# Attention scores of a batch over four row groups at once, with the order around them rearranged

## The diff under test

The two halves of a batch's scores become one block that steps over all four row groups. On every engine the order in `body` is rearranged to go with it: batch 1's scores come before the v product, the transposes of x̂ (and their modulation) use the first score bank and come ahead of the q, k transposes, the first transposes for the MLP come in the middle of stage 2, the high part of the second MLP weight moves from the middle of stage 2 to its end, and on VectorE the statistics, the normalisation for the MLP and the low halves change places.

```diff
@@ -267,14 +267,14 @@
             act.dma_start(col[:, :], cols).then_inc(l_col, 16)
             act.dma_start(wada[:, :, 2 * C:4 * C], wada_in[:, :, 2 * C:4 * C]).then_inc(l_ada, 16)
 
-            def modulate(at, n, t, ready):
+            def modulate(at, n, t, ready, bank=b_t):
 
                 t.wait(act, at)
                 for k in range(KT):
                     for b in range(2):
                         one_b = bass.ds(at.times(2, b), 1)
                         half = slice(b * P, (b + 1) * P)
-                        last = nc.scalar.activation(xm[:, k, half], b_t[:, k * TOK + b * P:k * TOK + (b + 1) * P], ACT.Identity,
+                        last = nc.scalar.activation(xm[:, k, half], bank[:, k * TOK + b * P:k * TOK + (b + 1) * P], ACT.Identity,
                                                     scale=mod[:, 2 * n, k, one_b], bias=mod[:, 2 * n + 1, k, one_b])
                 last.then_inc(ready.sem, 1)
 
@@ -333,48 +333,42 @@
 
             def body(at, general, stage):
 
-                after = at.ahead(1)
-                exps(at, 0, 0, general)
+                after, before = at.ahead(1), at.ahead(-1)
+                for half in range(2):
+                    exps(at, 0, half, general)
                 if stage < 3:
                     for b in range(2):
                         squares(after, b)
-                if 0 < stage < 3:
-                    o_high(at.ahead(-1), 1)
-                exps(at, 0, 1, general)
+                exps(at, 1, 0, general)
+                if stage > 0:
+                    o_high(before, 1)
+                exps(at, 1, 1, general)
                 if stage < 3:
                     v_out(after)
-                else:
-                    o_high(at.ahead(-1), 1)
                 values_out(at, 0)
-                if stage == 1:
-                    modulate(at.ahead(2), 0, t_done, xm_ready)
+                if stage < 2:
+                    modulate(at.ahead(2), 0, t_done, xm_ready, b_s[0])
                 elif stage == 2:
-                    act.wait_ge(l_fc2, 16)
-                    nc.scalar.activation(w2_hi[:, :, :], w2_raw, ACT.Copy).then_inc(s_w2hi, 1)
-                exps(at, 1, 0, general)
-                if stage == 1:
+                    modulate(zero(), 1, m_t, m_xm, b_s[0])
+                if stage < 3:
                     qk_high(after, 0)
-                exps(at, 1, 1, general)
-                o_high(at, 0)
-                if stage in (0, 2):
-                    qk_high(after, 0)
-                if stage == 0:
-                    modulate(at.ahead(2), 0, t_done, xm_ready)
-                if stage < 3:
+                    o_high(at, 0)
                     qk_high(after, 1)
                 else:
-                    gelus(zero(), (0, 1))
+                    gelus(zero(), (0,))
+                    o_high(at, 0)
+                    gelus(zero(), (1, 2))
                 values_out(at, 1)
                 if stage == 3:
-                    gelus(zero(), (2,))
+                    gelus(zero(), (3,))
                     modulate(zero(1), 1, m_t, m_xm)
-                    gelus(zero(), (3,))
                     o_high(at, 1)
                 if stage == 0:
                     act.wait_ge(l_fc1, 16)
                     nc.scalar.activation(w1_hi[:, :, :], w1_raw[:, :, :], ACT.Copy).then_inc(s_w1hi, 1)
                 if stage == 2:
-                    modulate(zero(), 1, m_t, m_xm)
+                    act.wait_ge(l_fc2, 16)
+                    nc.scalar.activation(w2_hi[:, :, :], w2_raw, ACT.Copy).then_inc(s_w2hi, 1)
 
             def phase1(general):
                 body(zero(), general, 0)
@@ -479,17 +473,15 @@
                     sub(w1_lo[:, :, :], w1_raw[:, :, :], w1_hi[:, :, :]).then_inc(s_w1lo, 1)
                 if general:
                     maxima(at, 0)
+                    maxima(at, 1)
                 if stage == 0:
                     pool.wait_ge(s_rstd1, 1)
                     normalise(at.ahead(2))
                 if stage < 3:
                     v_pad(at.ahead(1), 0)
-                if general:
-                    maxima(at, 1)
+                    v_pad(at.ahead(1), 1)
                 if stage > 0:
                     residual(at.ahead(-1), 0, y_ready, g_ready, x1_ready)
-                if stage < 3:
-                    v_pad(at.ahead(1), 1)
                 if stage == 2:
                     pool.wait_ge(s_w2hi, 1)
                     sub(w2_lo[:, :, :], w2_raw, w2_hi[:, :, :]).then_inc(s_w2lo, 1)
@@ -723,48 +715,44 @@
             def body(at, general, stage):
 
                 after, before = at.ahead(1), at.ahead(-1)
-                if 1 <= stage < 3:
-                    x1_ready.wait(dve, at.ahead(-2))
-                    link(stats(at.ahead(-2), 1))
                 if general:
                     soft_general(at, 0, 0)
+                    soft_general(at, 0, 1)
                 if stage == 3:
                     split_xm(zero(), m_xm, m_hi, m_lo)
                 if stage > 0:
                     divide(before, 1)
+                if stage < 3:
+                    norm_sums(after, 0)
+                if 1 <= stage < 3:
+                    x1_ready.wait(dve, at.ahead(-2))
+                    link(stats(at.ahead(-2), 1))
+                if stage < 3:
+                    sums = norm_sums(after, 1)
                 if general:
-                    soft_general(at, 0, 1)
-                if stage < 3:
-                    norm_sums(after, 0)
-                    sums = norm_sums(after, 1)
+                    soft_general(at, 1, 0)
                 if stage > 0:
                     o_low(before, 1)
+                if general:
+                    soft_general(at, 1, 1)
                 if stage < 3:
 
                     factors = {0: (0, 4, 8), 0.5: (0, 8, B), 2: (1, 0, 2 * (NPAIR - 3))}.get(stage)
                     norms(sums, factors, s_rstd1 if stage < 1 else None)
                     for b in range(2):
                         qk_norm(after, b)
-                divide(at, 0)
-                if 0 < stage < 2:
-                    split_xm(at.ahead(2), xm_ready, xm_hi_ready, xm_lo_ready)
-                elif stage == 2:
+                if stage == 2:
                     normalise2(zero())
                 elif stage == 3:
                     normalise2(zero(1))
-                if general:
-                    soft_general(at, 1, 0)
-                if 0 < stage < 2:
+                divide(at, 0)
+                if stage < 2:
+                    split_xm(at.ahead(2), xm_ready, xm_hi_ready, xm_lo_ready)
+                o_low(at, 0)
+                if stage < 3:
                     qk_low(after, 0)
-                if general:
-                    soft_general(at, 1, 1)
-                o_low(at, 0)
                 if stage > 0:
                     proj_out(before)
-                if stage in (0, 2):
-                    qk_low(after, 0)
-                if stage == 0:
-                    split_xm(at.ahead(2), xm_ready, xm_hi_ready, xm_lo_ready)
                 if stage < 3:
                     qk_low(after, 1)
 
@@ -928,14 +916,14 @@
 
         @block.tensor
         def _(pe):
-            def transposes(at, ready, done, bank_free=None):
+            def transposes(at, ready, done, bank_free=None, bank=b_t):
 
                 ready.wait(pe, at)
                 if bank_free:
                     bank_free[0].wait(pe, bank_free[1])
                 for b in range(2):
                     for k in range(KT):
-                        last = nc.tensor.transpose(b_t[:, k * TOK + b * P:k * TOK + (b + 1) * P],
+                        last = nc.tensor.transpose(bank[:, k * TOK + b * P:k * TOK + (b + 1) * P],
                                                    xhat[:, b, k * P:(k + 1) * P], ident)
                 last.then_inc(done.sem, 1)
 
@@ -979,17 +967,15 @@
                     last = nc.tensor.transpose(b_qk[b][:, n * P:(n + 1) * P], qkn[:, b, n * P:(n + 1) * P], ident)
                 last.then_inc(qkt_done.sem, 1)
 
-            def scores(at, b, half, general, first):
-
-                if half == 0:
-                    qk_ready.wait(pe, at, b + 1)
-                quads = (2 * half, 2 * half + 1)
+            def scores(at, b, general, first):
+
+                qk_ready.wait(pe, at, b + 1)
                 if b or not first:
-                    (masked if general else p_ready).wait(pe, at if b else at.ahead(-1), QUADS * (1 - b) + quads[1] + 1)
+                    (masked if general else p_ready).wait(pe, at if b else at.ahead(-1), QUADS * (1 - b) + QUADS)
                 ts = slice(b * P, (b + 1) * P)
                 for t in range(KT):
                     for n, (k_part, q_part) in enumerate(((kn_hi, qm_hi), (kn_hi, qm_lo), (kn_lo, qm_hi))):
-                        for r in quads:
+                        for r in range(QUADS):
                             rows32 = slice(32 * r, 32 * r + 32)
```

(89 more changed lines are left out.)

## The program it belongs to

```python
x = x + attn(_ln(x) * (scale1 + 1.0) + shift1) * gamma1
h = _gelu_tanh((_ln(x) * (scale2 + 1.0) + shift2) @ Wfc1.T + bfc1)
x = x + (h @ Wfc2.T + bfc2) * gamma2

def attn(xin):
    q, k, v = split(xin @ Wqkv.T + qkv_bias)           # 16 heads of 16 channels
    qn = q / norm(q) * exp(min(scale_mul_log, log(100)))
    kn = k / norm(k)
    p = softmax(einsum("bhqd,bhkd->bhqk", qn, kn) + attn_bias)
    o = einsum("bhqk,bhkd->bhqd", p, v)
    return o @ Wproj.T + bproj
```

## Baseline

| what | value |
|---|---|
| median of three runs | 267.34 us |
| the profiled execution: its time is among the runs of 267.13 to 270.38 us; its span | 266.5 us |
| busy: TensorE / VectorE / ScalarE / GpSimd | 237.0 / 187.3 / 136.8 / 99.7 us |
| from 102.3 to 118.5 us (one turn of the loop), busy: TensorE / VectorE / ScalarE | 15.74 / 12.05 / 11.28 us |
| from 151.0 to 166.5 us (last pair), busy: TensorE; granted clock | 9.90 us; 0.78 |
| GpSimd's subtract for the low part of the second MLP weight | starts at 153.14, takes 4.68 us |
| TensorE idle before the first q, k transposes of the first `body`, until VectorE's norms | 3.77 us |

### One profiled run, no edit

One profiled execution on the slowest core, in us unless ns is written; L12 is line 12 of the kernel. 1 busy time (PEld: TensorE's weight loads), 2 busy tenths in 40 slices (PEclk: granted clock), 3 DMA queues, 4 the chain that ended last, 5 costly groups with the idle time before them and its releaser, 6 DMA issues.

```text
span 266.5 us, 6150 instructions
## 1 busy us (share of the span) xinstructions
PE 237.0 (89%) x2230; PEld 207.0 (78%) x2230; DVE 187.3 (70%) x497; ACT 136.8 (51%) x305; POOL 99.7 (37%) x86
## 2 busy tenths in 40 slices
PE   2885595998999999999999929999999999999994
PEld 2465464767878787777868729999999999999994
DVE  4679826689788676876868781666994649966566
ACT  2422535578759586684857923855334352424310
POOL 1123000492530616225141460326608163351744
PEclk9996589599999999999999968999999999999999
DMA  6991087005000000000000000000010110101012
GB/s 223 343 370 41 12 344 290 0 4 157 2 0 1 0 0 0 0 0 0 0 0 0 2 0 2 1 2 0 4 39 0 39 39 0 39 0 39 4 39 79
DMA packets 8501, 14.12 MB, mean 53 GB/s; under 512 B 640, under 2 KB 6528, under 8 KB 7968
## 3 DMA queue, kind: packets, MB, share of 16 engines
q1 hardware_dynamic: 8064, 13.32, 14.3%
q10 hardware_dynamic: 416, 0.55, 0.6%
HBM read 11.73 MB, written 2.13 MB: 52 GB/s over the span
## 4 chain that ended last, share of the span: by engine, by line
PE 65%; DVE 15%; ACT 8%; issue 5%; DMA 3%; SPq 1%; ACTq 0%; DVEq 0%
PE bank L948 47%; PE bank L994 5%; PE bank L1009 5%; ACT wada L310 3%; DMA mask_t<-in_maskT 3%; PE bank L938 2%; DVE xm_lo L650 2%; PE bank L966 2%; PE bank L1017 2%; ACT xm L277 2%; PE bank L1023 2%; DVE qkn L672 1%; DVE n L654 1%; PE bank L979 1%; ACT qm_hi L298 1%
## 5 line engine op out<-in xcount | busy, mean ns | idle before, releaser
L330 ACT ACTIVATE prob<-bank,col 128x256 f32<-128x256 f32 x64 | 26.8, 474 | 45.1 <-PE bank L948 45.1
L948 PE MATMUL bank<-xm_hi,w_hi 128*128 128x256 f32 x128 | 37.2, 291 | 5.6 <-DVE xm_lo L650 5.6
L431 POOL TENSOR_TENSOR hid_lo<-prob,hid_hi 128x512 fp32r<-128x512 f32 x16 | 20.9, 1321 | 46.3 <-DVE hid_hi L862 46.3
L460 POOL TENSOR_TENSOR wq_raw<-wq_raw,gam 128x512 f32<-128x512 f32 x15 | 20.0, 1336 | 47.6 <-DVE wq_raw L705 47.6
L948 PE MATMUL bank<-xm_lo,w_hi 128*128 128x256 f32 x128 | 36.6, 286 | 0.0
L948 PE MATMUL bank<-xm_hi,w_lo 128*128 128x256 f32 x128 | 36.6, 286 | 0.0
L948 PE MATMUL bank<-w_hi,hid_hi 128*128 128x256 f32 x128 | 36.2, 283 | 0.0
L948 PE MATMUL bank<-w_hi,hid_lo 128*128 128x256 f32 x128 | 35.8, 279 | 0.0
L948 PE MATMUL bank<-w_lo,hid_hi 128*128 128x256 f32 x128 | 35.8, 279 | 0.0
L948 PEld LDWEIGHTS bank<-xm_hi,w_hi 128*128 128x128 f32 x128 | 24.8, 194 | 6.0 <-issue 6.0
L948 PE MATMUL bank<-wq_hi,xm_hi 128*128 128x512 f32 (+1 forms) x64 | 24.5, 384 | 2.2 <-DVE xm_lo L650 1.7
(11 more groups left out here) (124 smaller groups left out, 603.5 us busy)
## 6 DMA issues: line engine op xcount, KB each, us to landing
gam<-gammas_scratch SPq DMA_DIRECT2D x4, 1024.0 KB, 8.0
out<-xs SPq DMA_DIRECT2D x7, 256.0 KB, 2.2
xs<-in_x SPq DMA_DIRECT2D x3, 512.0 KB, 9.7
wada<-in_wadaT SPq DMA_DIRECT2D x2, 512.0 KB, 7.7
w_raw<-in_wfc1T SPq DMA_DIRECT2D x1, 1024.0 KB, 10.2
w_raw<-in_wfc2T SPq DMA_DIRECT2D x1, 1024.0 KB, 5.5
row<-in_rows SPq DMA_DIRECT2D x1, 520.0 KB, 8.3
xs<-in_x SPq DMA_DIRECT2D x2, 256.0 KB, 4.9
```

The lines of the kernel that those rows point to most:

```text
L330: last = nc.scalar.activation(hid[:, n, :], b_h[u][:, t * TOK:(t + 1) * TOK], ACT.Gelu_apprx_tanh, bias=col[:, COL_B1 + n:COL_B1 + n + 1])
L431: return nc.gpsimd.tensor_tensor(dst, whole, hi.bitcast(f32), ALU.subtract)
L460: nc.gpsimd.tensor_tensor(yg[:, :, :], yb[:, :, :], gam[:, two, g, :], ALU.mult).then_inc(gated.sem, 1)
L948: last = nc.tensor.matmul(dst, a, w, start=start and n == 0, stop=stop and n == len(steps) - 1)
```

## Expected

TensorE was taken to bound phase 1, then a chain through VectorE after the change; 267.3 - 2.3 + 1.8 + 2.8 - 6 = 263.6 us, range 257.5 to 268.5 us.

## Measured

Run time went up by 1.8%.

The changed kernel takes 274.34 us (median of four runs, 272.45 to 277.3) against 268.86 us for the kernel before (four runs, 267.13 to 270.75): ratio 1.018, interval 1.009 to 1.027. It is slower, outside the range of 257.5 to 268.5 us. The profiled execution took 274.48 us, with a span of 272.7 us.

The account below looks back on a forecast made before the run.

Parts of the forecast that it names:

- A batch's scores take 0.9 us instead of 1.8: Phase 1 on TensorE: four row groups run side by side, 1.8 us less work per pair, 14 us for eight pairs.
- A turn becomes bound by a chain through VectorE, at 15.7 us: Loop turn: o_high, o_low and norms delay the q, k transposes to about 11.2 us; 0.45 us less per turn.
- The waits of about 1.5 us in each turn leave the clock alone: Loop turns on TensorE: the sum of 263.6 us counted no loss from a lower granted clock behind the new waits.
- the strongest way to slower: Loop turns: new waits of 1.5 us lower the clock, about 2 us in each of five, 273 us; over 2% slower 0.07.
- The first pair loses 1.8 us: First pair: transposes of the next x wait for GpSimd's normalisation ahead of the q, k transposes, 1.8 us lost.
- The last pair but one loses 2.8 us: Stage 2: TensorE waits about 4 us for the MLP's normalised x, costing 2.8 us with the slower clock after it.
- The last pair gains 6 us: Last pair: the 5.57 us wait and slow matmuls behind it go; new waits for ScalarE leave about 6 us gain.
- - 2.3 (second pair and turns): Second pair and loop turns: 0.45 us less per turn through the VectorE chain, 2.3 us over five turns.

Follow-up runs that it names:

- a second kernel with the same turns: The changed kernel with the MLP's first transposes and the first pair's transposes of the next x put back at their old places: 272.64 us, ratio 1.015.
- a third: The changed kernel with the MLP's first transposes, their normalisation and modulation put back at the end of the last pair but one: 277.28 us, ratio 1.032.

## Looking back

### Why the prediction was wrong

The forecast was 263.6 us, a small gain; the kernel became slower, 274.3 us against 268.9 (1.018, interval 1.009 to 1.027).

The main cause of the slowdown is TensorE's granted clock. Before, batch 1's scores stood behind batch 0's values, where they filled the time that VectorE needs for the q, k norms. The change moves them ahead and halves them, so TensorE now stands idle ahead of the q, k transposes or of the transposes that come before them: 1.85 us in each loop turn (none before), 2.6 in the second pair (0.7 before), 4.3 in the last pair but one (0.3 before, at another place), 7.9 in the first (3.8 before). Behind the long waits, and behind some of the short ones, it goes on at the half clock (granted 0.50; four transposes take 1.05 to 1.12 us instead of 0.66). With unread products put into these waits and nothing else changed, the kernel took 268.5 us, ratio 1.000 (0.996 to 1.004) to the kernel before, so the slowdown was gone. By the traces, from the first scores to the end, 5.2 us came back of 5.7 lost. 4.3 of them lie in the second pair, a slow loop turn and the last pair but one, where the clock was full before the change and fell only with it. Another 1.6 lie in the first pair, whose clock was low before the change too (0.73, then 0.78), so there the products also mend an older loss.

Point by point:

- *A batch's scores take 0.9 us instead of 1.8.* Right. The block of four row groups takes 0.92 us, and TensorE's busy time fell by 11 us although part of its work ran at the half clock. With the block alone in the old order a turn took 15.33 us instead of 16.2. The Trainium skill, "TensorE: Matmul & The Clock Gate", section "Part 3: Packing small matmuls — row/col tiling", states that matmuls in different row groups run side by side; the trace agrees: a block of 24 matmuls takes 0.92 us, where one of twelve took 0.91.
- *A turn becomes bound by a chain through VectorE, at 15.7 us.* The mechanism was right, the size off: turns took 16.28 us, no shorter than before the change. The low part of the previous attention output ended at 7.9 us of the turn, as forecast. The mis-sized term is the norms behind it: from its start to the first normalised q, k they took 3.3 us, not 2.8, since GpSimd's bias add met a step of them and stretched it from 0.23 to 0.74 us. So the q, k transposes began at 11.6 us, not 11.2; the rest of the turn took 0.2 us more than forecast. That the chain binds is shown by a run with the previous pair's o transposes and the high part of its output put ahead of batch 1's scores and exponentials, which frees the norms from that wait: the turns fell to 15.7 us and the kernel to 269.7, although GpSimd's add still met the norms.
- *The waits of about 1.5 us in each turn leave the clock alone.* This step failed. The fall of the clock was named as the strongest way to slower (273 us), but the sum put it at nothing in the turns, without a measured row for it, and gave 0.07 to anything over 2% slower. A wait of 1.85 us was enough in one of four turns (17.84 us against 16.28), in one of four of a second kernel with the same turns and in two of four of a third. With the block alone in the old order the clock fell behind waits of 1.47 and 1.54 us, each followed by one of 0.56, in the second pair and the last but one. That 273 us is near the measured time is luck: it had each of five turns lose 2 us, where one lost 1.6 and the second pair 1.0, and the rest came from the other terms.
- *The first pair loses 1.8 us.* It lost 1.9, as its wait grew from 3.8 to 7.9 us; with the transposes of the next x put back behind the q, k transposes it took 22.3 us again. But the same program took 24.1, 24.7 and 25.1 us for this pair in three kernels, so the closeness is in part luck.
- *The last pair but one loses 2.8 us.* It lost 4.2. Filling its wait gave back 1.85; the rest is the wait itself. Putting the MLP's transposes back to its end gave back only 0.4, since TensorE then waited 3.1 us for the norms and slowed as well.
- *The last pair gains 6 us.* This failed too: it gained 2.9, which is what its wait shrank by. The wait for the low half went from 5.57 to 2.63 us, not to nothing: VectorE starts the split 1.5 us after the pair's first scores, when it has done the last low halves of q, k, and its second step still took 1.64 us beside GpSimd. The matmuls behind it ran at the half clock as before, for about 3 us.

The sum by the pairs of the trace (first, second, four turns, last but one, last): +1.9 + 0.7 + 1.9 + 4.2 - 2.9 = +5.8 us (5.7 before rounding), where the forecast had +1.8 - 2.3 (second pair and turns) + 2.8 - 6 = -3.7. The second pair with the turns (4.9 us off) and the last pair (3.1 us off) make most of the gap. Of the 4.9, the fallen clock makes 2.5, by what the unread products gave back there, and 2.4 are the chain.

What stays open: why of turns with the same wait one loses the clock and another does not; no run here separates the wait's length from its moment.

### What to carry to other kernels

Work taken off a full TensorE becomes idle time wherever another engine's chain comes next, and the idle time can cost more than the work did, because what follows may run at the half clock. So look at what the removed or moved work was hiding: keep the shorter block where the wait would be, and shorten the chain behind it in the same step. The block alone, in the old order, took a turn from 16.2 to 15.3 us; the kernel as a whole was not shown to gain by it (ratio 0.9935, interval 0.985 to 1.002), since in two other pairs the shorter block left waits of 1.5 us and the clock fell. When a change brings new waits of this size, count the clock into the sum as a case with a price: here it fell behind 4 of 12 waits of 1.85 us, at 1.6 us each. Unread products in the waits are a quick way to tell its share; compare stretch by stretch, as they also mend falls that were there before.

### What the runs showed of the hardware

Over three kernels with the same turns, the granted clock fell behind a wait of 1.85 us in 4 of 12 turns (0.90 over such a turn), at 1.6 us a fall. It did not fall in the four turns of the run with the o transposes first, with waits of 1.08 to 1.36 us. The length of the wait does not settle it: with the block alone it fell in pairs with a wait of 1.47 or 1.54 us and one of 0.56 behind it, and with the o transposes first it did not fall behind one of 1.60 us in the second pair. The Trainium skill, "TensorE: Matmul & The Clock Gate", section "HAM oscillation — how this bites in real kernels", describes a loop that waits in each round and starts the next at the half clock, and advises to regroup the work so that TensorE stays busy. The trace agrees in kind. Here, though, the waits are shorter than that loop's (1.85 us, with only 0.6 us of further idle time in a turn of 16.3), and the fall comes in some turns only.

A small VectorE step of 0.23 us took 0.74 us when it met a GpSimd add of 0.73 us between buffers. Where they meet depends on the order: in the loops of three kernels with different orders it was another step of the norms each time, and in the loop before the change no step at all.
